# Second mixture of experts: each tile's up weights copied to fixed addresses, shared by VectorE, ScalarE and GpSimd

## The edit

Before the up matmuls of a tile, its 1024 high and 1024 low up-weight columns are copied to one of two fixed buffers: VectorE copies the high half and 384 low columns, ScalarE 256, GpSimd 384. The up matmuls swap their operands: a block of 128 weight columns is stationary and the rows, 128 columns, move. The hidden tile so comes out turned, and turn_hidden with its PSUM tiles is gone. The rows that the attention stage scatters from are held in that stage instead of for both layers, which needs a memset of their eight destination columns there.

```diff
         @block.gpsimd
+            def copy_up(i):
+                if i >= ROUTED:
+                    return
+                wait(pool, up_ready, i - 1)
+                pool.tensor_copy(up_lo[i % 2][:, 640:W1], w_lo[:, bass.ds(of(i), 1), 640:W1].bitcast(F32)).then_inc(half_copied, 1)
...
+            copy_up(0)
+            copy_up(1)
+            copy_up(2)
             for i in range(ROUTED):
...
                 pool.wait_ge(scaled, i + 1)
                 apart(pool, marks)
                 pool.indirect_dma_start(target, bass.IndirectOffsetOnAxis(ap=rows[k][:, ID:ROW].bitcast(I32), axis=0),
                                         y[k], None, compute_op=ALU.add).then_inc(added[i % 2], 16)
+                copy_up(i + 3)
...
         @block.scalar
             def hidden(i):
                 act.wait_ge(up_ready, i + 1)
-                wait(act, h_turned, i - 1)
+                wait(act, h_lo_ready, i - 1)
                 act.activation(h[i % 2][:], u_ps[i % 2][:], ACT.Gelu_apprx_tanh).then_inc(h_ready, 1)
             def high(i):
-                act.activation(h_hi[i % 2][:], h_ps[i % 2][:], ACT.Copy).then_inc(h_hi_ready, 1)
+                act.activation(h_hi[i % 2][:], h[i % 2][:], ACT.Copy).then_inc(h_hi_ready, 1)
+            def copy_up(i):
+                wait(act, up_ready, i - 1)
+                act.activation(up_lo[i % 2][:, 384:640], w_lo[:, bass.ds(of(i), 1), 384:640].bitcast(F32), ACT.Copy).then_inc(part_copied, 1)
...
             for i in range(ROUTED):
                 features(i + 3)
                 hidden(i + 2)
                 high(i + 1)
+                copy_up(i + 3)
...
         @block.vector
+            def copy_up(i):
+                wait(dve, up_ready, i - 1)
+                dve.tensor_copy(up_hi[i % 2], w_hi[:, bass.ds(of(i), 1), 0:W1].bitcast(F32))
+                dve.tensor_copy(up_lo[i % 2][:, 0:384], w_lo[:, bass.ds(of(i), 1), 0:384].bitcast(F32)).then_inc(copied, 1)
...
             for i in range(ROUTED):
                 low(i + 3)
                 hidden_low(i + 1)
+                copy_up(i + 3)
                 wait(dve, added[i % 2], 16 * ((i - BUFS) // 2 + 1))
                 dve.wait_ge(down_ready, i + 1)
                 dve.tensor_scalar(y[i % BUFS], o_ps[i % 2][:, 0:D], rows[i % BUFS][:, bass.ds(of(i) + D, 1)], None, ALU.mult).then_inc(scaled, 1)
...
         @block.tensor
             def up(i):
                 pe.wait_ge(x_lo_ready, i + 1)
+                pe.wait_ge(copied, i + 1)
+                pe.wait_ge(half_copied, i + 1)
+                pe.wait_ge(part_copied, i + 1)
                 wait(pe, h_ready, i - 1)
-                for c in range(DC):
-                    cols = slice(F2 * c, F2 * c + F2)
-                    high, low = (w[:, bass.ds(of(i), 1), cols] for w in (w_hi, w_lo))
-                    pe.matmul(u_ps[i % 2][:], x_hi[i % 2][:, c, :], high, start=(c == 0), stop=False)
-                    pe.matmul(u_ps[i % 2][:], x_hi[i % 2][:, c, :], low, start=False, stop=False)
-                    last = pe.matmul(u_ps[i % 2][:], x_lo[i % 2][:, c, :], high, start=False, stop=(c == DC - 1))
+                for f in range(FC):
+                    for c in range(DC):
+                        cols = slice(F2 * c + P * f, F2 * c + P * f + P)
+                        to = u_ps[i % 2][:, f, :]
+                        pe.matmul(to, up_hi[i % 2][:, cols], x_hi[i % 2][:, c, :], start=(c == 0 and f == 0), stop=False, skip_group_check=True)
+                        pe.matmul(to, up_hi[i % 2][:, cols], x_lo[i % 2][:, c, :], start=False, stop=False, skip_group_check=True)
+                        last = pe.matmul(to, up_lo[i % 2][:, cols], x_hi[i % 2][:, c, :], start=False, stop=(c == DC - 1), skip_group_check=True)
                 last.then_inc(up_ready, 1)
...
             for i in range(ROUTED):
                 turn_rows(i + 3)
                 up(i + 2)
-                turn_hidden(i + 1)
                 down(i)
```

More of the change, by code:

```diff
@@ L113, in place_tiles @@
         self.padding = sbuf(st, "rt_padding", [P, ROW])
-        self.all_rows = sbuf(st, "rt_rows", [P, NT, ROW])
-        self.rows = self.all_rows[:, 0:PAIR, :]
-        self.group_rows = [self.rows[:, GROUP * r:GROUP * (r + 1), :] for r in range(2)]
         self.rank = sbuf(st, "rt_rank", [P, PAIR, E])
@@ L136, in place_tiles, with hold_rows @@
         self.clear_at = sbuf(st, "rt_clear_at", [1, ROUTED], I32)
+    def hold_rows(self, sbuf, st, name):
+        self.all_rows = sbuf(st, name, [P, NT, ROW])
     def load(self, sp, aps, loaded):
@@ L908, in pair_attention_stage @@
     with ExitStack() as st:
+        rt.hold_rows(sbuf, st, "pa_rows")
         late = {e: [w2_hi[:, e, GROUP * D * r:GROUP * D * (r + 1)].bitcast(F32) for r in range(2)] for e in (4, 6, 7)}
@@ L938, in pair_attention_stage @@
                  "kv_ready q_ready kv_read q_read first_ready scores_ready exp_ready attn_ready proj_ready ha_ready summed logits_ready "
-                 "logits_read gate_exp_ready chosen_ready counted placed table_step table_ready slabs_ready stored padded w_hi_ready").split()
+                 "logits_read gate_exp_ready chosen_ready counted placed table_step table_ready slabs_ready stored padded w_hi_ready rows_zeroed").split()
         (first_added, second_added, step, first_turned, attn_turned, second_turned, lT_ready, attnT_ready, l2T_ready,
          kv_ready, q_ready, kv_read, q_read, first_ready, scores_ready, exp_ready, attn_ready, proj_ready, ha_ready, summed, logits_ready,
-         logits_read, gate_exp_ready, chosen_ready, counted, placed, table_step, table_ready, slabs_ready, stored, padded, w_hi_ready) = (
+         logits_read, gate_exp_ready, chosen_ready, counted, placed, table_step, table_ready, slabs_ready, stored, padded, w_hi_ready, rows_zeroed) = (
              sem("pa_" + n) for n in names)
@@ L1012, in scatter @@
             def scatter(g):
+                pool.wait_ge(rows_zeroed, 1)
                 pool.wait_ge(placed, g + 1)
@@ L1019, in _ @@
             power(0, 0)
+            pool.memset(rt.all_rows[:, :, DEST:ID], 0.0).then_inc(rows_zeroed, 1)
             power(0, 1)
@@ L1720, in second_mixture_stage @@
 def second_mixture_stage(nc, block, sbuf, psum, sem, keep, ln, routing, routed_rows, target):
-    ident, w_hi, w_lo, rows, rows_in, y, words_ready, w_lo_ready = keep
+    ident, w_hi, w_lo, rows, rows_in, y, words_ready, w_lo_ready, scattered = keep
     ln_w, ln_b, w_qkv = ln
@@ L1734, in second_mixture_stage @@
         h_lo = [sbuf(st, f"m2_h_lo{i}", [P, FC, P], F32R) for i in range(2)]
+        up_hi, up_lo = ([sbuf(st, f"m2_{n}{i}", [P, W1], F32R)[:] for i in range(2)] for n in ("up_hi", "up_lo"))
         x_ps = [psum(st, f"m2_x_ps{i}", [P, CW])[:, 0:D].rearrange("p (c n) -> p c n", c=DC) for i in range(2)]
         u_ps = [psum(st, f"m2_u_ps{i}", [P, FC, P]) for i in range(2)]
-        h_ps = [psum(st, f"m2_h_ps{i}", [P, FC, P]) for i in range(2)]
         o_ps = [psum(st, f"m2_o_ps{i}", [P, CW]) for i in range(2)]
         marks = sem("m2_marks")
-        x_turned, x_ready, x_hi_ready, x_lo_ready, up_ready, h_ready, h_turned, h_hi_ready, h_lo_ready, down_ready, scaled = (
-            sem("m2_" + n) for n in ("x_turned", "x_ready", "x_hi_ready", "x_lo_ready", "up_ready", "h_ready", "h_turned", "h_hi_ready",
+        x_turned, x_ready, x_hi_ready, x_lo_ready, up_ready, h_ready, copied, h_hi_ready, h_lo_ready, down_ready, scaled = (
+            sem("m2_" + n) for n in ("x_turned", "x_ready", "x_hi_ready", "x_lo_ready", "up_ready", "h_ready", "copied", "h_hi_ready",
                                      "h_lo_ready", "down_ready", "scaled"))
+        half_copied, part_copied = sem("m2_half_copied"), sem("m2_part_copied")
         added = [sem(f"m2_added{i}") for i in range(2)]
@@ L1756, in _ @@
         def _(pool):
-            pool.wait_ge(words_ready, 2)
+            def copy_up(i):
[3 more added lines that the diff above has]
+                pool.tensor_copy(up_lo[i % 2][:, 640:W1], w_lo[:, bass.ds(of(i), 1), 640:W1].bitcast(F32)).then_inc(half_copied, 1)
+            pool.wait_ge(words_ready, 2)
+            of = experts(nc, rt, mybir.EngineType.Pool)
+            pool.wait_ge(w_lo_ready, E)
+            pool.wait_ge(scattered, 16 * NT * TOP)
+            copy_up(0)
+            copy_up(1)
+            copy_up(2)
             for i in range(ROUTED):
@@ L1800, in high @@
                     return
-                act.wait_ge(h_turned, i + 1)
+                act.wait_ge(h_ready, i + 1)
                 wait(act, down_ready, i - 1)
-                act.activation(h_hi[i % 2][:], h_ps[i % 2][:], ACT.Copy).then_inc(h_hi_ready, 1)
+                act.activation(h_hi[i % 2][:], h[i % 2][:], ACT.Copy).then_inc(h_hi_ready, 1)
+            def copy_up(i):
+                if i >= ROUTED:
+                    return
+                wait(act, up_ready, i - 1)
```

(32 more changed lines are left out.)

## The program it belongs to

```python
ln2_out = _layernorm(hidden_after_attn, ln2_weight, ln2_bias)
x = ln2_out.reshape(-1, H)
logits = jnp.einsum('th,eh->te', x, router_weight)
gate = jax.nn.softmax(logits, axis=-1)
top_probs, top_idx = jax.lax.top_k(gate, TOP_K)
h_mid = jax.nn.gelu(jnp.einsum('th,ehf->etf', x, moe_w1))
expert_out = jnp.einsum('etf,efh->eth', h_mid, moe_w2)
...
moe_out = jnp.einsum('eth,et->th', expert_out, weights).reshape(S, B, H)
return hidden_after_attn + moe_out
```

## Baseline

| | |
|---|---|
| median of 3 runs | 1082.79 us (1079.48 to 1093.4) |
| profiled execution | 1079.54 us, span 1077.8 us |
| busy: PE, DVE, ACT, POOL | 86%, 74%, 68%, 57% of the span |
| PE busy from 940 to 1048 us | 108.00 us of 108.00, granted clock 1.00 of 2.4 GHz |
| POOL, DVE, ACT busy there | 50.80, 50.22, 71.62 us |
| adds to the output (L1772) | 39, from 941.9 to 1073.6 us, median 1.558 us on POOL |
| of the chain of waits after 880 us | up matmuls (L1866 to L1868) 24.8%, down 22.9%, turning the hidden tile (L1877) 7.3%, DMA of the adds 9.7% |

### One profiled run, no edit

The page is one execution under the profiler, slowest core; times in us unless marked ns, Lnnn a source line. Parts: engine busy times, 40 slices in busy tenths (PEclk is TensorE's granted clock), DMA queues, the critical chain, the costliest instruction groups (busy, mean ns, idle before and its releaser), DMA issues. The chain is left out here.

```text
span 1077.8 us, 22664 instructions
## 1 busy us (share of the span) xinstructions
PE 930.0 (86%) x6178; PEld 811.2 (75%) x6178; DVE 799.7 (74%) x2315; ACT 735.9 (68%) x1651; POOL 610.6 (57%) x745
## 2 busy tenths in 40 slices
PE   7899999999999999999999849678753882499996
PEld 5578888888888998988888637568752662399995
DVE  7579989899898998988888798465458776244443
ACT  2278888888888998989989656235564552466663
POOL 2368878777676676755555364544572147244444
PEclk8889999999999999999999969799976885699998
DMA  9166666667566666665666031348926013444453
GB/s 308 38 184 182 177 179 181 177 175 199 156 189 198 179 190 179 192 205 165 192 175 199 28 133 42 115 147 270 320 86 196 21 69 133 107 77 78 76 82 45
DMA packets 110549, 162.83 MB, mean 151 GB/s; under 512 B 15993, under 2 KB 84089, under 8 KB 109402
## 3 DMA queue, kind: packets, MB, share of 16 engines
q1 hardware_dynamic: 99272, 142.16, 44.6%
q0 software_dynamic: 10560, 19.18, 7.8%
q10 hardware_dynamic: 594, 0.04, 0.0%
HBM read 110.63 MB, written 25.53 MB: 126 GB/s over the span
## 5 line engine op out<-in xcount | busy, mean ns | idle before, releaser
L2154 POOL TENSOR_SCALAR probs<-probs,inv_sum 128x1024 f32<-128x1024 f32 (+3 forms) x128 | 301.4, 2368 | 172.9 <-DVE inv_sum L2305 172.9
L2287 DVE TENSOR_TENSOR pT_lo<-t_ps,pT_hi 128x512 fp32r<-128x512 f32 (+1 forms) x320 | 202.8, 634 | 21.1 <-ACT pT_hi L2182 20.6
L2200 ACT ACTIVATE probs<-probs,neg_max 128x1025 f32<-128x1025 f32 (+7 forms) x256 | 197.6, 772 | 29.9 <-DVE neg_max L2265 28.6
L2369 PE MATMUL t_ps<-ident,probs 128*128 128x128 f32 x1152 | 180.3, 275 | 1.1 <-DVE pT_lo L2287 1.1
L2182 ACT ACTIVATE pT_hi<-t_ps 128x512 fp32r<-128x512 f32 (+1 forms) x320 | 175.3, 549 | 6.4 <-PE t_ps L2369 3.2
L2389 PE MATMUL o_ps<-pT_hi,values 128*128 128x256 f32 x576 | 174.8, 323 | 5.3 <-DVE pT_lo L2287 3.5
L2265 DVE CUSTOM_DVE_ANT_0 probs<-s_ps,bias_set,neg_null 128x512 f32<-128x512 f32 (+3 forms) x256 | 164.3, 642 | 4.5 <-PE s_ps L2338 2.8
L2369 PEld LDWEIGHTS t_ps<-ident,probs 128*128 128x128 f32 x1152 | 142.2, 141 | 31.3 <-DVE pT_lo L2287 3.1
L2390 PE MATMUL o_ps<-pT_lo,values 128*128 128x256 f32 x576 | 150.2, 280 | 0.0
L2337 PE MATMUL s_ps<-k_hi,q_hilo 128*128 128x512 f32 (+3 forms) x384 | 143.1, 373 | 4.7 <-DVE neg_max L2265 1.5
L2338 PE MATMUL s_ps<-k_lo,q_one 128*128 128x512 f32 (+3 forms) x384 | 134.4, 350 | 0.0
(11 more groups left out here) (348 smaller groups left out, 2135.3 us busy)
## 6 DMA issues: line engine op xcount, KB each, us to landing
bias_set<-bias_dram SPq DMA_DIRECT2D x16, 1024.0 KB, 5.4
bias_set<-bias_dram SPq DMA_DIRECT2D x16, 896.0 KB, 5.4
bias_set<-bias_dram SPq DMA_DIRECT2D x16, 768.0 KB, 4.9
bias_set<-bias_dram SPq DMA_DIRECT2D x16, 640.0 KB, 4.7
q_hilo<-q_hi SPq DMA_DIRECT2D x128, 64.0 KB, 2.0
q_hilo<-q_lo SPq DMA_DIRECT2D x128, 64.0 KB, 2.0
q_one<-q_hi SPq DMA_DIRECT2D x128, 64.0 KB, 2.0
bias_set<-bias_dram SPq DMA_DIRECT2D x16, 512.0 KB, 5.5
```

Source lines behind the costliest of these rows:

```text
L2154: last = pool.tensor_scalar(keys, keys, inv_sum[:, x.set, unit, h:h + 1], None, ALU.mult)
L2200: act.activation(p, p, ACT.Exp, scale=-1.0, bias=neg_max[:, x.set, row.unit, h:h + 1], accum_out=row_sum[:, x.set, row.unit, h:h + 1]).the ...
L2287: dve.tensor_tensor(pT_lo[n % 3][:, 0:count, :], t_ps[TURNS["slot", n] % 3][:, 0:2 * P * count].rearrange("p (n q) -> p n q", n=count), pT ...
L2369: last = pe.transpose(t_ps[at % 3][:, P * (2 * m + h):P * (2 * m + h) + P], probs_row(x, row, h)[:, 1 + P * (k + m):1 + P * (k + m) + P], ...
```

## A guess before measuring

TensorE bounds the second mixture before; after, a loop of engine orders does: 7.7 us of chain plus 2.6 of up matmuls, 10.3 a tile. 36 x (10.3 - 3.47) = 246 us more, less some microseconds at the end: 1322 us, 1235 to 1430.

## On the chip

The kernel now needs 28.9% more time.

| | before | changed |
|---|---|---|
| median | 1084.16 us (4 runs, 1079.48 to 1093.4) | 1395.16 us (4 runs, 1393.17 to 1399.99) |
| ratio to before | | 1.289, 95% interval 1.2826 to 1.2953 |
| span of the profiled execution | 1077.8 us | 1397.8 us |
| first to last add to the output | 941.9 to 1073.6 us | 964.1 to 1393.7 us |

The kernel is 29% slower. The spans differ by 320.0 us, 9 more than the medians, since the runs profiled are the changed kernel's slowest and nearly the fastest of the kernel before. The adds are 11.31 us apart on the mean (429.6 / 38) and were 3.47 us apart, which is 297.9 of the 320; the first 36 of the 38 distances are 11.3 to 12.2 us each, and the last two, with no up matmuls left between them, 2.5.

The account below looks back on a forecast made before the run.

Parts of the forecast that it names:

- The loop: Second mixture: up(i+3) waits for GpSimd's copy behind its add of tile i, which follows up(i+2); 10.3 us a tile.
- The length of that chain: Second mixture, last up matmul of one tile to the first of the next, through the other engines: 7.7 us.
- Its parts up to the low half: In the chain, from the last up matmul's end to the low half's end: 1.85 us.
- from the scaling to the start of the add: In the chain, from VectorE's scaling to the start of GpSimd's add: 0.8 us.
- VectorE's copies: In the chain, copies of 1024 and 384 up-weight columns at 1.1 ns a column: 1.55 us.
- From the add's start to GpSimd's copy: In the chain, GpSimd's add of 1.75 us, then 0.3 us of issue before its copy.
- GpSimd's copy itself: In the chain, GpSimd's copy of 384 columns behind its add: near 0.9 us, at most 1.0.
- the last signal: End of the chain, the signal after GpSimd's copy that lets the next up matmuls begin: 0.1 us.
- the up matmuls of a tile: Twenty-four matmuls on TensorE: 1.6 us by columns, 2.5 by weight loads, over 5 at 1.2 GHz; 2.6 taken.
- A round: Second mixture, chain plus up matmuls: 10.3 us a tile instead of 3.47, 36 times, 246 us more.
- from TensorE's last matmul to the end: End of the kernel: the wait for adds there was to shrink by some microseconds.
- The strongest case for a gain: Second mixture: copies run ahead, matmuls keep 0.058 us each, 17 us saved, 1066 us; chance of faster 0.03.

## Afterwards

### Why the prediction was right, and the size that was off

The change made the kernel 311 us slower, 1395.16 against 1084.16 us. The main cause is a loop of engine orders: GpSimd copies its share of tile i+3's weights only behind its add of tile i, that add stands behind almost everything else, and all of that begins with the up matmuls of tile i+2. So each tile pays the whole round, 11.8 us where it took 3.47. With GpSimd's copy put ahead of its add, and nothing else changed, the kernel took 1193.7 us: 201 of the 311 us were in that order.

- The loop, one tile a round for all tiles but the first three, was foreseen from the order of the instructions in each engine, and it is there: 6.46 us pass from the last up matmul of one tile to the first of the next, where before TensorE never waited.
- The length of that chain was put at 7.7 us. Its parts up to the low half (1.85 foreseen, 1.87 measured) and from the scaling to the start of the add (0.8 and 0.81) held. VectorE's copies were priced by a subtraction at 1.1 ns a column, 1.55 us; they cost 0.69 and 0.36 us, overlap a little, and add 0.89. From the add's start to GpSimd's copy were 1.75 + 0.3 foreseen and 1.00 measured. GpSimd's copy itself took 1.08, where 0.9 was taken and 1.0 called the most, the last signal 0.21, not 0.1.
- The size that was off is the up matmuls of a tile: 2.6 us was taken, 5.35 measured. The prediction had named over 5 us as what 1.2 GHz would make of them and had seen that TensorE would idle for half of a tile, and then summed the value near 2.4 GHz. That was the term that missed: the stage ran at a mean granted clock of 0.59, with TensorE waiting some 3.4 us in every tile. The same set took 2.86 us at 2.4 GHz, so the clock makes 2.5 of the 2.75 us that were missing. With matmuls of about 4.3 us that nobody reads put into that wait, the clock was 0.99, a tile took 9.1 instead of 11.8 us, and the kernel 1304.1 us: the clock is at least 91 of the 311 us.
- The two misses offset each other in part. A round was put at 10.3 us and 36 rounds at 246 us more than before; by the steady 11.81 us they cost 36 x (11.81 - 3.47) = 300. These 54 are most of the 73 us by which the forecast of 1322 us was short, within its range of 1235 to 1430. That it lies inside is in part luck: with the matmuls as they were and the chain as long as foreseen, 36 x 1.24 = 45 us more, the kernel would by this estimate have taken 1440 us. Of the rest 9.4 us came before the first add, which the sum left out; and from TensorE's last matmul to the end 6.7 us passed instead of 9.2, a gain of 2.5 where the sum had taken some 7.
- The strongest case for a gain had been copies that run ahead and up matmuls 0.058 us apart, 1066 us. With all three engines' copies put ahead of what waits for the up matmuls, TensorE was busy for 96% of the time at a clock of 0.99, and the kernel took 1132.4 us, still 4.6% over before: the matmuls of 128 columns came 0.111 us apart. Twenty-four of them are 2.67 us, where six of 512 columns and four transposes had been 1.84.

Of the 49 us that remain with all copies ahead, 0.83 us x 39 = 32 are these matmuls, by this estimate; the others were not taken apart. In the profiled runs of the four edited kernels and the changed one the stage began between 928.3 and 939.0 us, before at 926.2. Whether the change has a part in this was not tested. The parts of 201 and 91 us overlap, since with GpSimd's copy ahead the clock rose too (0.79 on the mean); they are not to be added.

On the 0.111 us: that the load of new weights sets this pace, and not the 128 columns, fits the rows. At a granted clock near 1.00 the pace of matmuls that each have new weights hardly depends on their columns, from 8 to 256. Before the change, sixteen of 8 columns took 1.85 us, 0.11 to 0.12 each, four transposes of 128 columns 0.44, 0.11 each, and the down matmuls of 256 columns came 0.117 us apart. The transposes that the change took away thus already showed the price of what it added. At a clock of 0.50 the sixteen took 3.58 us; the up matmuls went from 0.111 to 0.213 the same way. No run took the weight loads away, so it stays an inference. The Trainium skill's page "TensorE: Matmul & The Clock Gate", section "LDWEIGHTS (loading the stationary operand)", prices a load by its columns, at 1.2 columns a nanosecond, which is 107 ns for 128. At 2.4 GHz the pace of 0.111 us agrees; at 1.2 GHz it is 0.213, twice the page's figure. The records of the loads themselves are longer, with medians of 0.192 us in the kernel with all copies ahead and 0.333 in the changed one, and overlap one another. The measurement decides.

### What to carry to other kernels

When work for a later tile is put into an engine's stream, ask what already stands ahead of it there, and follow that back: if the chain leads to the step that the work is to feed, every tile pays the whole round, and by that order more buffers would not help (no run here tried them). Copy ahead of waits, not behind them: the same copies cost 201 us less with one call moved. And price matmuls at the clock that the new idle time will leave them, since here, with a wait of some 3.4 us in each tile, the up matmuls around it took 5.35 us, which take 2.86 at 2.4 GHz.

### What the runs showed of the hardware that was not expected

- Work that nobody needs made the kernel faster: five fp32 matmuls more in a tile took it from 1395.2 to 1304.1 us, ten to 1437.4.
- A matmul of 512 fp32 columns shows in the trace as two records, 0.43 us apart at a granted clock of 1.00 (twenty records for ten matmuls, 8.75 us).
- GpSimd's next instruction starts 1.00 us after an indirect add of 1.57 us began: the two records overlap, so the length of the add is not what the instruction behind it pays.
- VectorE's copy of 384 columns took 0.353 us (median) in the changed kernel, where GpSimd does nothing at that time, and 0.660 with all copies ahead, where it meets GpSimd's work. There, between 960 and 1110 us, it matters when the copy begins. The copies that began up to 0.44 us after an add, some wholly inside it, still took 0.35; those that began 0.75 to 0.90 us after it took 0.57 to 0.67, and those that met more of GpSimd's own copy 0.91. GpSimd's adds took 1.79 instead of 1.57 us on the median.

```profile
969.22 1.98 POOL L1789 DMA_INDIRECT out_dram<-yacc,xs  x1 [2.41 <-DMA out_dram<-yacc,xs]
969.65 0.35 DVE L1860 CAST m_up_lo<-w 128x384 fp32r x1
...
973.09 1.80 POOL L1789 DMA_INDIRECT out_dram<-yacc,xs  x1 [0.85 <-DVE yacc L1885]
...
973.98 0.66 DVE L1860 CAST m_up_lo<-w 128x384 fp32r x1
974.34 1.07 POOL L1765 CAST m_up_lo<-w 128x384 fp32r x1
```

The Trainium skill's page "SBUF — State Buffer", section "SBUF: two separate sides", tells of a port pair that VectorE and GpSimd share and lock for a whole instruction. That both engines' instructions grow when they meet agrees in direction; the copy of 0.35 us inside the add shows that the record of an add is not a lock of that length. No run here changed the timing alone.
